# Moving the start of the second FFN (norm, logits, routing of its first chunks) into the last attention rows

## The diff under test

For the second FFN alone: GpSimd applies the norm of chunks 0 and 1 in row 14 (VectorE did) and makes their x_lo; VectorE copies chunk 0's transposed input to xt_sb and x_hi in row 14. TensorE transposes chunk 0 in row 14 and chunk 1 in row 15, and computes chunk 0's logits in row 15. ScalarE computes exp(-x) in place of the sigmoid for these two chunks, and VectorE adds 1 and takes the reciprocal. VectorE routes chunk 0 in three pieces in row 15. What finishes row 15 (its output product, division, projection, residual) is put among the first blocks of chunk 0, and so are chunk 1's logits; combine of chunk 0 is transposed in block 0, not 2.

The diff, cut (left out: two new semaphores, two changed waits ahead of statistics, the first FFN's unchanged calls):

```diff
...
                 steps.link(nc.gpsimd.memset(ones_cols, 1.0))
                 assert steps.n == ALL_CONSTS
+            def x_lo_part(f, c):
+                cols = ds(c * CT, CT)
+                pool.wait_ge(xhi_ready, f + 1)
+                nc.gpsimd.tensor_tensor(x_lo[:, cols], xt_sb[:], x_hi[:, cols].bitcast(F32),
+                                        ALU.subtract).then_inc(xlo_ready, 1)
+            def ln_apply(p, x0, n):
+                pool.wait_ge(rstd_ready, p + 1)
+                pool.wait_ge(xt_ready, p + XT_CREDIT)
+                for t in range(n):
+                    last = nc.gpsimd.tensor_scalar(xn[:, t * H:(t + 1) * H], X[:, x0 + t * H:x0 + (t + 1) * H],
+                                                   meanvar[:, t, 0:1], rstd[:, t:t + 1], ALU.subtract, ALU.mult)
+                last.then_inc(xn_ready, 1)
             def ffn(f0, ln0):
-                def x_lo_part(f, c):
-                    cols = ds(c * CT, CT)
-                    pool.wait_ge(xhi_ready, f + 1)
-                    nc.gpsimd.tensor_tensor(x_lo[:, cols], xt_sb[:], x_hi[:, cols].bitcast(F32),
-                                            ALU.subtract).then_inc(xlo_ready, 1)
                 def lo_part(n, j):
                     pool.wait_ge(gated_hi_done, n + 1)
...
                             shift_of(c + (2 + ln0), TILES, c + shift0(f0))
                         if j == 5 and nxt2:
                             x_lo_part(c + f0 + 2, c + 2)
+                        if j == 2 and not prev and f0 > 0:
+                            bias(ROWS - 1)
                         if j >= 1:
                             lo_part(n0 + (j - 1), j - 1)
                         elif prev:
...
                     stack_dup(a + 1)
                 if has(a, 2):
                     rstd_of(a + (2 + LN_ATT), 2)
+                if last(a + 1):
+                    ln_apply(LN_FFN2, 0, TILES)
+                    rstd_of(LN_FFN2 + 1, TILES)
                 if has(a, -1):
                     bias(a - 1)
-                if last(a):
-                    rstd_of(LN_FFN2 + 1, TILES)
+                if last(a + 1):
+                    ln_apply(LN_FFN2 + 1, CT, TILES)
+                    x_lo_part(CHUNKS, 0)
             constants()
             ffn(0, 0)
...
             rstd_of(LN_FFN2, TILES)
             row(ROWS - 2, 0)
             row(ROWS - 1, 1)
-            row(ROWS, 0)
+            x_lo_part(CHUNKS + 1, 1)
             ffn(CHUNKS, LN_FFN2)
...
                     act.wait_ge(scores_tok_ready, f)
                 nc.scalar.activation(scores_t[:], bank[:, 0:P], ACT.Sigmoid).then_inc(scores_ready, 1)
+            def scores_exp(f, bank):
+                act.wait_ge(logits_ready, f + 1)
+                act.wait_ge(scores_tok_ready, f)
+                nc.scalar.activation(scores_t[:], bank[:, 0:P], ACT.Exp, scale=-1.0).then_inc(scores_exp_ready, 1)
             def weights_copy(f):
                 act.wait_ge(combine_tok_t, f + 1)
...
                                 act.wait_ge(w_lo_ready[1], 1)
                             act.wait_ge(s_used, m0 + (j - 4 + S_CREDIT))
                             nc.scalar.activation(silu_g[:, (j - 1) % 4], pG[:, j % 2], ACT.Silu).then_inc(silu_done, 1)
+                        if not prev and f0 > 0:
+                            if j == 0:
+                                weights_copy(f)
+                            if j == 1:
+                                on_copy(ROWS - 1)
                         if j == 2 and not prev:
-                            weights_copy(f)
+                            if f0 == 0:
+                                weights_copy(f)
                             ln_apply(c + (ln0 + 2), (c + 2) * CT, c + shift0(f0))
                         if j == 6 and nxt2:
                             scores(f + 2)
...
                     norms(a + 1)
                 if has(a, 0):
                     k_features(a, 2)
+                if last(a):
+                    scores_exp(CHUNKS, T0[:])
+                if has(a, 0):
                     k_features(a, 3)
                 if has(a, 1):
                     stack_copy(a + 1, 2)
...
             row(ROWS - 2, 0)
             row(ROWS - 1, 1)
+            x_hi_part(CHUNKS + 1, 1, LN_FFN2 + 1, T1[:])
             o_copy(ROWS - 1)
-            x_hi_part(CHUNKS, 0, LN_FFN2, FIRST_BANKS[0])
-            on_copy(ROWS - 1)
-            scores(CHUNKS, FIRST_BANKS[0])
-            x_hi_part(CHUNKS + 1, 1, LN_FFN2 + 1, FIRST_BANKS[1])
-            scores(CHUNKS + 1, FIRST_BANKS[1])
+            scores_exp(CHUNKS + 1, T1[:])
             ffn(CHUNKS, LN_FFN2)
...
                 chunk(CHUNKS - 1, True, False, False)
                 add_y(f0 + CHUNKS - 1, CHUNKS - 1, T2 if f0 == 0 else T0)
+            def sigmoid(f):
+                dve.wait_ge(scores_exp_ready, f - CHUNKS + 1)
+                nc.vector.tensor_scalar(scores_t[:], scores_t[:], 1.0, None, ALU.add).then_inc(scores_den_ready, 1)
+                dve.wait_ge(scores_den_ready, f - CHUNKS + 1)
+                nc.vector.reciprocal(scores_t[:], scores_t[:]).then_inc(scores_ready, 1)
             def route(f, first, last):
                 steps = Steps(dve, route_step, f * ROUTE_STEPS)
...
                     v_copy(a + 1, 0, 1 - p)
                     v_copy(a + 1, 1, 1 - p)
                     norm_parts(a + 1)
+                if last(a):
+                    sigmoid(CHUNKS)
                 if has(a, -1):
                     divide(a - 1)
                 if last(a):
-                    ln_apply(LN_FFN2, 0, TILES)
-                    dve.wait_ge(att_x_done, 4)
-                    ln_stats(LN_FFN2 + 1, CT, TILES)
+                    route_scores(CHUNKS, T0[:])
+                    route(CHUNKS, 0, 4)
                 if has(a, 1):
                     stack_copy(a + 1, 3)
                 if has(a, 2):
                     ln_apply(a + (2 + LN_ATT), (a + 2) * BT, 2)
+                elif last(a + 1):
+                    dve.wait_ge(att_x_done, 4)
+                    ln_stats(LN_FFN2 + 1, CT, TILES)
                 if has(a, -1):
                     add_projection(a - 1)
+                if last(a + 1):
+                    dve.wait_ge(xt_ready, LN_FFN2 + 1 + XT_CREDIT)
+                    dve.wait_ge(logits_ready, CHUNKS)
+                    dve.wait_ge(xlo_ready, CHUNKS)
+                    nc.vector.tensor_copy(xt_sb[:], T2[:])
+                if last(a):
+                    route(CHUNKS, 4, 8)
                 if has(a, 3):
                     att_stats(a + 3)
                 elif a == ROWS - 3:
...
                     ln_stats(LN_FFN2, 0, TILES)
                 if has(a, 0):
                     kv_mask(a)
+                if last(a + 1):
+                    nc.vector.tensor_copy(x_hi[:, 0:CT], T2[:]).then_inc(xhi_ready, 1)
+                if last(a):
+                    route(CHUNKS, 8, ROUTE_STEPS + 1)
                 if has(a, 1):
                     stack_copy(a + 1, 1)
...
             row(ROWS - 2, 0)
             row(ROWS - 1, 1)
+            sigmoid(CHUNKS + 1)
             divide(ROWS - 1)
-            x_lo_part(CHUNKS, 0, FIRST_BANKS[0])
-            ln_apply(LN_FFN2 + 1, CT, TILES)
-            route_scores(CHUNKS, FIRST_BANKS[0])
-            route(CHUNKS, 0, ROUTE_STEPS // 3)
-            add_projection(ROWS - 1)
-            x_lo_part(CHUNKS + 1, 1, FIRST_BANKS[1])
-            route(CHUNKS, ROUTE_STEPS // 3, ROUTE_STEPS + 1)
             ffn(CHUNKS, LN_FFN2)
...
                     last = nc.tensor.transpose(bank[:, t * P:(t + 1) * P], xn[:, t * H:(t + 1) * H], ident[:])
                 last.then_inc(xt_ready, 1)
-            def logits(f, c, bank=None):
-                if bank is None:
-                    bank = T1[:]
-                    pe.wait_ge(xhi_ready, f + 1)
-                else:
-                    pe.wait_ge(xlo_ready, f + 1)
+            def logits(f, bank=T1[:], copied=xhi_ready):
+                pe.wait_ge(copied, f + 1)
                 for t in range(TILES):
                     last = nc.tensor.matmul(bank[t * TS:(t + 1) * TS, 0:P], gk[:], xt_sb[:, t * P:(t + 1) * P],
                                             start=True, stop=True, tile_position=(0, t * TS))
...
                         if j == 0 and not prev:
                             if first:
                                 pe.wait_ge(w_lo_ready[0], 1)
+                            if f0 > 0:
+                                pe.wait_ge(exp_done, 8 * ROWS - 1 + EXP_CREDIT)
+                                pe.wait_ge(xlo_ready, f + 1)
                             gate_product(0, cols)
+                            if f0 > 0:
+                                o_product(ROWS - 1)
+                                logits(f + 1)
                         if j + 1 < BLOCKS:
                             if j >= 1:
                                 pe.wait_ge(silu_done, n0 + (j + SILU_CREDIT))
...
                         if prev or j >= 3:
```

(47 more changed lines are left out.)

## The program it belongs to

```python
scores = sigmoid(x @ gate_kernel)                 # 16 experts, 4 groups
# top 2 groups by their two best scores, top 4 experts in them, weights scaled to sum 2.5
g, u = einsum('nh,ehm->enm', x, w_gate), einsum('nh,ehm->enm', x, w_up)
y = einsum('ne,enh->nh', combine, einsum('enm,emh->enh', silu(g) * u, w_down))
ffn = y + (silu(x @ sw_gate) * (x @ sw_up)) @ sw_down     # y plus the shared expert

x = x + 0.5 * ffn(layernorm(x))
x = x + linear_attention(layernorm(x))
x = x + 0.5 * ffn(layernorm(x))
```

## The kernel as it stood

| what | value |
|---|---|
| time, median of 3 runs | 563.03 us (562.99 to 567.06) |
| time of the profiled execution, and its span | 563.26 us, 561.5 us |
| busy over the span: PE, DVE, ACT, POOL | 89%, 71%, 69%, 48% |
| PE busy, granted clock, 360 to 370 us | 9.37 of 10 us, 1.00 |
| 370 to 375 us | 2.49 of 5 us, 0.83 |
| 375 to 380 us | 2.38 of 5 us, 0.50 |
| 380 to 385 us | 3.66 of 5 us, 0.50 |
| 385 to 390 us | 5.00 of 5 us, 0.80 |
| 390 to 395 us | 2.33 of 5 us, 1.00 |
| 395 to 400 us | 1.23 of 5 us, 0.72 |
| 400 to 405 us | 5.00 of 5 us, 0.59 |
| 405 to 410 us | 5.00 of 5 us, 1.00 |
| 420 to 430 us | 10.00 of 10 us, 1.00 |

### One profiled run, no edit

One profiled execution on the slowest core, in us unless ns is written; L12 is line 12 of the kernel. 1 busy time (PEld: TensorE's weight loads), 2 busy tenths in 40 slices (PEclk: granted clock), 3 DMA queues, 4 the chain that ended last, 5 costly groups with the idle time before them and its releaser, 6 DMA issues.

```text
span 561.5 us, 11656 instructions
## 1 busy us (share of the span) xinstructions
PE 501.9 (89%) x3152; PEld 382.9 (68%) x3152; DVE 399.0 (71%) x1207; ACT 388.7 (69%) x772; POOL 268.1 (48%) x298
## 2 busy tenths in 40 slices
PE   1359999999999777999999999967699999999996
PEld 0247777787787565767676767645487787787784
DVE  2848888988987644566666666555688988897854
ACT  3438777877855354888888888844578877876552
POOL 2426766766766441122222122212466766776563
PEclk9988999999999886999999999977799999999999
DMA  5453561462464200000000000000662563563461
GB/s 186 118 110 82 116 150 43 112 152 56 96 152 102 52 0 1 1 2 0 0 0 0 0 1 2 1 2 2 150 147 66 119 163 72 117 152 100 94 151 37
DMA packets 25600, 40.83 MB, mean 73 GB/s; under 512 B 3288, under 2 KB 8800, under 8 KB 25568
## 3 DMA queue, kind: packets, MB, share of 16 engines
q1 hardware_dynamic: 25136, 38.69, 29.6%
q10 hardware_dynamic: 432, 1.77, 0.9%
HBM read 37.83 MB, written 2.62 MB: 72 GB/s over the span
## 4 chain that ended last, share of the span: by engine, by line
PE 83%; DVE 5%; issue 5%; ACT 4%; POOL 1%; DMA 1%; POOLq 0%; ACTq 0%; DVEq 0%
PE pG L1169 7%; PE pG L1170 6%; PE pG L1171 6%; PE pY L1169 5%; PE pY L1171 5%; PE pY L1170 5%; PE T L1340 5%; PE T L1333 5%; PE pU L1169 4%; PE pU L1170 4%; PE pU L1171 4%; PE pU L1388 3%; PE pU L1409 3%; PE pG L1374 3%; PE pC L1171 2%
## 5 line engine op out<-in xcount | busy, mean ns | idle before, releaser
L465 POOL TENSOR_TENSOR gated_lo<-gated,gated_hi 128x512 fp32r<-128x512 f32 x144 | 186.0, 1295 | 104.4 <-ACT gated_hi L539 103.0
L539 ACT ACTIVATE gated_hi<-gated 128x512 fp32r<-128x512 f32 x144 | 90.8, 631 | 82.7 <-DVE gated L937 81.6
L623 ACT ACTIVATE silu_g<-pG 128x512 f32<-128x512 f32 x128 | 75.7, 591 | 3.6 <-PE pG L1171 3.2
L1169 PE MATMUL pG<-x_hi,w_hi 128*128 (+1 forms) x144 | 66.6, 463 | 10.4 <-ACT silu_g L623 10.3
L931 DVE TENSOR_TENSOR pU<-pU,silu_g 128x512 f32<-128x512 f32 x80 | 56.0, 699 | 26.1 <-PE pU L1171 24.7
L937 DVE TENSOR_TENSOR gated<-pU,cw 128x512 f32<-128x512 f32 x80 | 55.3, 692 | 18.0 <-issue 14.0
L1169 PE MATMUL pY<-gated_hi,w_hi 128*128 128x512 f32 x144 | 57.7, 400 | 6.4 <-POOL gated_lo L465 6.4
L1170 PE MATMUL pG<-x_lo,w_hi 128*128 (+1 forms) x144 | 58.6, 407 | 0.0
L1171 PE MATMUL pG<-x_hi,w_lo 128*128 (+1 forms) x144 | 58.4, 405 | 0.0
L1171 PE MATMUL pY<-gated_hi,w_lo 128*128 128x512 f32 x144 | 57.2, 397 | 0.0
L1170 PE MATMUL pY<-gated_lo,w_hi 128*128 128x512 f32 x144 | 56.9, 395 | 0.0
(11 more groups left out here) (139 smaller groups left out, 1137.6 us busy)
## 6 DMA issues: line engine op xcount, KB each, us to landing
cw<-combine_rows SPq DMA_DIRECT2D x128, 256.0 KB, 5.7
X<-x_dram SPq DMA_DIRECT2D x8, 256.0 KB, 2.7
out_dram<-X SPq DMA_DIRECT2D x8, 256.0 KB, 2.1
exp_k<-wall_dram ACTq DMA_DIRECT2D x1, 576.0 KB, 5.0
silu_g<-wall_dram ACTq DMA_DIRECT2D x1, 576.0 KB, 6.3
gated<-wall_dram ACTq DMA_DIRECT2D x1, 576.0 KB, 7.8
combine_rows<-cwt SPq DMA_DIRECT2D x16, 32.0 KB, 1.8
wqkv_sb<-wqkv_dram SPq DMA_DIRECT2D x1, 192.0 KB, 2.8
```

What stands on the lines that cost most here:

```text
L465: nc.gpsimd.tensor_tensor(gated_lo[:, j % 3], gated[:, j % 3], gated_hi[:, j % 3].bitcast(F32), ALU.subtract).then_inc(gated_lo_done, 1)
L539: return nc.scalar.activation(o, i, ACT.Copy)
L623: nc.scalar.activation(silu_g[:, (j - 1) % 4], pG[:, j % 2], ACT.Silu).then_inc(silu_done, 1)
L1169: nc.tensor.matmul(o, w_h, x_h, start=start, stop=False)
```

## Timing with the edit

The edit saved 2.6% of the run time.

The changed kernel took 548.97 us (median of 4 runs, 547.89 to 549.61), the kernel before, timed again beside it, 564.69 us; the ratio is 0.9736, with a 95% interval of 0.9698 to 0.9774. The profiled executions took 563.26 and 548.74 us, their spans are 561.5 and 546.9 us: 14.6 us less.

What follows compares the result with a forecast made beforehand. A chain, no full engine, bounds the time: row 15's output product at about 372 us, cwt copied about 377, plus 7.3 gives 384 against 396.87, nearly 13 us earlier; forecast 550.8 us, range 546.0 to 555.5.

Steps and rivals of the forecast that it cites:

- 0.93 chance: Whole kernel: the forecast's chance of faster by over 1%, against 0.05 for within 1% and 0.02 for slower by over 1%.
- nearly 13 us: Second FFN's chunk 0: restart moves earlier, 384 us against 396.87, from cwt copied at about 377 plus 7.3.
- Rows 14 and 15 longer by some 2.5 us: Last attention rows: added VectorE, exp, routing and TensorE work, less 2.4 us leaving row 15; its output product starts about 372.
- ScalarE's 5 us from row 15's output product to the copy of cwt: After row 15: x_hi and xt_sb 1.2 us, o_copy 0.6, exp 0.3, Silu load 1.3, Silu 0.6; copy about 377.
- The half clock should come again, so nothing is counted for it.: TensorE after the wait for cw: half clock (398.8 to 404 us before) was expected again, so no gain was counted.

## Review

### Why the prediction was right

It forecast 550.8 us (546.0 to 555.5) against 563.03; 548.97 was measured, inside the range and in the direction of its 0.93 chance. Cause and direction were right; two of its terms were off, in opposite ways, and one expectation, of the clock, was wrong. That the sum came out within 1 us owes something to luck.

- **The main cause.** In the kernel before, the second FFN's first chunk stops until its expert weights have gone from cwt through DRAM into cw, and TensorE, idle for 5.47 us, goes on only behind that. The change copies cwt at 376.29 us instead of 389.60, 13.3 us earlier, and the span is 14.6 us shorter. The path behind the copy keeps its length (7.27 us before, 6.95 after). That the copy sets the end, and not the start of the gate products, two runs show: with the transpose of combine put back to block 2, the gate products started as early as in the changed kernel, but the kernel took 555.6 us, 6.6 more; and in the kernel before, with only that transpose moved to block 0, the first gate product moved by half a microsecond, counted from row 15's output product, and the kernel became 0.86% faster (ratio 0.9914, 0.9885 to 0.9944).
- **What holds TensorE now.** In the changed kernel the path through DRAM hardly does: ahead of the restart TensorE waits 0.18 us behind it, and it is idle for 0.78 us from 385 to 390 us. Its longest wait there, 1.40 us, is for row 15's residual. By these numbers a still earlier copy would bring about 1 us, an estimate that no run tests.
- **Which parts carry it.** Both do. Norm, logits, sigmoid and routing inside the last rows bring combine 9.3 us earlier; a transpose that follows it within 1.0 us, and not 5.2 us, brings the other 4 us. Neither gives the whole gain alone: the early transpose by itself brought 0.86%, everything but the early transpose 1.34% (ratio 0.9866, 0.9811 to 0.9920), both together 2.64%. The exponential form alone gives nothing measurable in the kernel before (ratio 0.9990, 0.9955 to 1.0025), and in the changed kernel it saves 2.6 us against ScalarE's Sigmoid (551.58 us).
- **The sum, "nearly 13 us".** The forecast compared 384 us with 396.87, the first product with cw (its 550.8 us takes off 12.2, slightly less than that sum). This product came at 383.24, 13.63 us earlier, and TensorE's restart behind it 13.64 us earlier (398.77 to 385.13).
- **Rows 14 and 15 longer by some 2.5 us.** They took 8.20 and 9.87 us (7.81 and 7.23 before): 3.0 us, 2.6 of them in row 15. The items that the forecast priced (two copies of 0.7 us, 2 us of TensorE work, 2.4 us that leave) leave about 1.5 us for the exponential, its two followers and the routing ahead of the mask. Those were sized too small: from the start of the exponential to the end of the reciprocal it took 1.66 us (364.88 to 366.54), 0.95 of them the reciprocal of 128 values a partition. The division of row 14 stands behind it, and TensorE waits behind both. The routing ahead of the mask costs about 1 us more: row 15's mask started 1.09 us after its transposes had ended (371.02 to 372.11), and 0.03 us after them before (369.17 to 369.20).
- **ScalarE's 5 us from row 15's output product to the copy of cwt.** It took 3.71 us. The copies to x_hi and xt_sb (1.2 us) were counted behind the output product; they ended at 372.0, before it began. This error and the one above partly cancel: the copy of cwt came at 376.29, where about 377 was forecast.
- **"The half clock should come again, so nothing is counted for it."** This step failed. The granted clock stayed at 1.00 in every stretch from 370 to 390 us. Before, TensorE stood idle for 5.47 us in one piece ahead of the restart and then ran at half clock until about 404 us. After, the remainder of row 15, the early products and a wait of 1.40 us for row 15's residual lie spread over the time of the DRAM path. From the restart to the logits of block 5 it took 5.25 us instead of 6.75: 1.5 us that the forecast had left out. The late transpose in the changed kernel made a wait of 5.89 us, and the half clock was back (0.50 from 390 to 395 us). It followed a shorter wait too: in the kernel before with only the transpose moved, the longest wait there was 2.37 us, and the clock fell to 0.50 from 389.3 to 392.7 us.

### What to carry to other kernels

At a boundary between stages, look for the transfer with the longest fixed path, and count from the moment when its input is written, not from the first matmul that starts. Bringing that input forward pays only if everything that the engines do in order between it and the transfer comes forward too: here a transpose written two blocks later would have given back 6.6 of the 15 us. When work is moved into a stage that is already dense, price each operation by its own row, and see which in-order queue holds the next stage's release behind it.

### What the runs showed of the hardware

VectorE's reciprocal over 128x128 took 0.954 us each of the two times, the addition of 1 over the same tile 0.218 us with GpSimd idle and 0.369 us with it busy; the reciprocal over 128x32 took 0.35 us.

GpSimd took 3.14 us for the norm of one chunk (four instructions, mean 796 ns each), VectorE 1.11 us before. In row 14 this cost nothing: the norm ended at 358.94, and TensorE came to its transposes at 359.67.

Small VectorE instructions were stretched beside GpSimd. Timeline of the changed kernel:

```profile
370.61 0.73 POOL L519 TENSOR_TENSOR X<-X,bout_rows 128x256 f32<-128x256 f32 x1 [3.55 <-DVE X L1118]
...
370.76 0.67 DVE L890 SCALAR_TENSOR_TENSOR masked<-g_rank,sfc 128x64 f32<-128x64 f32 x1
...
372.08 1.27 POOL L460 TENSOR_TENSOR x_lo<-xt_sb,x_hi 128x512 fp32r<-128x512 f32 x1 [0.74 <-ACT xt_sb L556]
372.11 0.42 DVE L1125 TENSOR_TENSOR kv_own<-pU,head_mask 128x256 f32<-128x256 f32 x1
...
372.44 0.93 DVE L921 TENSOR_SCALAR w_sum<-w_sum 128x4 f32<-128x4 f32 x1
```

The guard on w_sum, 4 values a partition, has a median of 0.17 us over its 16 executions; this one took 0.93 and ended at 373.37, where GpSimd's x_lo ended at 373.35. The product into kv_own, with one input in PSUM, ran its usual 0.42 us in the same stretch. The Trainium skill (SBUF — State Buffer, section "Who interferes with whom") says that VectorE and GpSimd share a pair of ports as an exclusive lock, held for a whole instruction, and that tensor_scalar can take it, as can an instruction with two inputs in SBUF while GpSimd reads there. These two rows agree: the guard took 0.93 us against 0.17, ending with GpSimd's instruction, and masked, with both inputs in SBUF, took 0.67 us against 0.22 in the next chunk and ended at 371.43, where GpSimd's addition to X ended at 371.34. One row does not: the addition of 1, also a tensor_scalar, took 0.37 us beside GpSimd's norm and ended at 365.56, while the norm's last instruction went on to 365.83, so it was slowed but did not wait for that end. The guard's wait cost little: combine was written by 374.99, and TensorE came to its transpose only at 375.74.
